# Node attention in a relational graph network: the weighing of an older node group is issued ahead of the first two edge sums

## The chip, the cores and the metric

The kernel runs on one core of a Trainium2 chip. The metric is the device time of one execution in microseconds (us). A core has TensorE (PE in the profile, its weight loads apart as PEld), VectorE (DVE), ScalarE (ACT), GpSimd (POOL) and SyncE (SP), which run side by side, each in the order of its own instruction list, and meet through semaphores.

## The reference

Two graph layers over 6250 nodes and 200000 edges (sorted by destination), with a residual and a layer norm behind each. The change is in the second layer:

```python
transformed = jnp.einsum('ni,rio->rno', x, W) + b[:, None, :]
msgs = transformed[edge_types, src]
agg = jnp.zeros((N_REL, num_nodes, D_OUT), x.dtype).at[edge_types, dst].add(msgs)
s = jnp.transpose(agg, (1, 0, 2))
qkv = s @ in_proj_w.T + in_proj_b
q, k, v = jnp.split(qkv, 3, axis=-1)
...
scores = jnp.einsum('nrhd,nshd->nhrs', q, k) / np.sqrt(hd)
probs = jax.nn.softmax(scores, axis=-1)
attn = jnp.einsum('nhrs,nshd->nrhd', probs, v).reshape(num_nodes, N_REL, D_OUT)
attended = attn @ attn_out_w.T + attn_out_b
aggregated_output = attended.mean(axis=1)
out = (aggregated_output + x[:, :D_OUT]) @ proj_w.T + proj_b
```

Every node has 6 sums (one for each relation) of 256 numbers, and attends over its own 6 sums with 4 heads; the mean over the 6 then goes through two projections.

## The kernel before

Four phases follow one another; the last, `relate_mix_phase`, holds the change and takes the span from about 2900 us to the end. In it a node group is 21 nodes, that is 126 rows (21 nodes by 6 relations); there are 300 groups, in 25 units of 12. Two pieces of work run interlaced, in turns:

- the edge sums. 1875 chunks of 128 gathered rows are each summed into 126 rows by one product with a one-hot matrix: `sums`, L1927, a float32 product of 128 rows, 126 stationary columns and 256 moving columns, which the profile shows as two weight loads and two matmuls. It goes to one of 3 PSUM banks `rm_pa`; VectorE adds it up (`rm_acc`, L2278) and frees the bank. SP stores finished groups to memory (`agg_rows`), from where ScalarE's queue loads them again as `rm_st` and `rm_srow`.
- the attention of group v, some 20 groups behind the sums, spread over several turns.

The loop body is a unit of 12 turns, x = 0 to 11 (`frame`), unrolled; a hardware loop runs units 1 to 22, and units 0, 23 and 24 are written out. In turn v (`turn`, in TensorE's block) TensorE is given, in this order:

1. `scores(v)`: two bf16 matmuls that lay down the mask (L1950), then q times k for 4 heads (L1958). Each product has 64 rows, so two stand in the array at a time, in its upper and its lower half of rows.
2. the first two edge sums.
3. `weigh(v - 2)` (L1985, `rm_pm`): for each head, the softmax divisors spread over a group matrix (`rm_gd`, 32 columns) times the exponentials `rm_pr`. The four products write partitions 0, 32, 64 and 96 of one tile, so they stand side by side in four strips of 32 columns of the array. It waits for `gd_done` (VectorE, a turn earlier) and `u_done` (ScalarE's copy of `gather(v - 4)`, since all of it shares the bank `rm_pm`).
4. in turns x = 3, 4 and 5 one part of the node projections of the unit before (`nodes`: L2018 with 64 stationary columns, L2025 and L2029, L2034).
5. `queries_keys` (L1940) for a group 4 turns ahead, two more sums, in some turns (x = 1, 2, 6, 7, 10, 11) a transpose `turn_rows` (L1973), then `turn_shares(v - 2)` (L1992), the other two or three sums, and `gather(v - 3)` (L2003).

ScalarE has in each turn: `rm_kp` copies (L2193), DMA issues, the 4 exponentials (L2094) of `exps(v)`, `copy_shares` (L2115, the result of `weigh`), `copy_qk` (L2103), `copy_rows` (L2109), `copy_gt` (L2121, the result of `turn_shares`) and `copy_u` (L2128, the result of `gather`). Once a unit, at the end of turn x = 6, it takes a square root, which loads its function table twice (L2135, L2094). VectorE has in each turn: the maxima of the scores (L2297), their scaling (L2305), the divisors (L2311, L2315), its 6 or 7 adds (L2278) and every fifth chunk five one-hot tiles (L2268).

`turn_shares` waits for `copy_shares`, which stands behind `exps(v)`, which waits for VectorE's maxima of `scores(v)`. `gather` waits for `copy_gt`. Sums go on until v = 279; in the last 20 turns there are none, so `weigh` follows `scores` there with nothing between them.

Of the kernel before, what the change touches and what calls it, by code (L numbers as in the profile page):

```python
# [39 lines left out]
SBW = 12  # L40
# [55 lines left out]
def past(i, n):  # L96

    return not isinstance(i, int) or i >= n
# [1543 lines left out]
def relate_mix_phase(nc, a, out, t):  # L1642


    with ExitStack() as ctx:
# [6 lines left out]
        AHEAD, WEIGH, GATHER, NODE = 4, 2, 3, 3  # L1652
# [136 lines left out]
        def chunks(k, r):  # L1789

            if not relating(k, r):
                return []
            return [(k * CHUNKS + q, q) for q in range(first_chunk(r), first_chunk(r + 1))]

        def another(i):
            return not (isinstance(i, int) and i >= NU - 1)

        def ahead(i, x):

            return (i, x + AHEAD) if x < SBW - AHEAD else (i + 1, x + AHEAD - SBW)  # L1800

        with nc.Block() as block:
# [88 lines left out]
            def _(eng):  # L1891
# [19 lines left out]
                def places(k, todo):  # L1911

                    if todo:
                        regs = nc.values_load_multi_w_load_instructions(
                            place[0:1, bass.ds(todo[0][0], len(todo))], engines=[mybir.EngineType.PE], min_val=0,
                            max_val=XR - 1, skip_runtime_bounds_check_because=why)[1]
                        for (c, q), reg in zip(todo, regs):
                            at[q] = reg

                def sums(k, c, q):  # L1920

                    if q % 5 == 0:
                        eng.wait_ge(hot, k * (CHUNKS // 5) + q // 5 + 1)
                        eng.wait_ge(kept, k * (CHUNKS // 5) + q // 5 + 1)
                    if past(c, BANKS):
                        eng.wait_ge(acc_done, c - BANKS + 1)
                    eng.matmul(p_a[q % BANKS][0:WR, 0:D], oh[:, q % OR, :],  # L1927
                               xg[:, bass.ds(at[q], 1), :].rearrange("p g c -> p (g c)"), start=True, stop=True
                               ).then_inc(summed, 1)

                def queries_keys(i, j):

                    c, piece = j % 4, j // 4
                    n = i * 12 + j
                    if c == 0:
                        eng.wait_ge(xt_done, i * 6 + 2 * piece + 2)
                    if past(n, 1):
                        eng.wait_ge(qk_done, n)
                    for k in range(2):
                        mm = eng.matmul(p_q[:, 0:QP], wt[:, k, c, :], xt[piece][:, k, :],  # L1940
                                        start=(k == 0), stop=(k == 1))
                    mm.then_inc(qk_ps, 1)

                def scores(v, i, x):

                    if past(v, 1):
                        eng.wait_ge(pr_done, v)
                    for e in range(2):

                        eng.matmul(p_sc[e][0:WR, 0:2 * WR], t.ident_b[0:WR, 0:WR], mask[:, :],  # L1950
                                   start=True, stop=False)
                    if x % 4 == 0:
                        eng.wait_ge(qk_done, i * 12 + x + 4)
                    at = slice(WR * x, WR * x + WR)
                    for b in range(2):
                        for e in range(2):
                            rows = slice(HD * e, HD * e + HD)
                            mm = eng.matmul(p_sc[e][0:WR, WR * b:WR * b + WR], qk[rows, b, at],  # L1958
                                            qk[rows, 2 + b, at], start=False, stop=(b == 1))
                            if b == 1:  # L1960
                                mm.then_inc(sc_ps, 1)

                def turn_rows(i, piece, k):

                    n = i * 6 + piece * 2 + k
                    if k == 0:
                        eng.wait_ge(st_in[piece], i * 16 + 16)
                    if past(n, 1):
                        eng.wait_ge(xt_done, n)
                    if piece == 0 and k == 0 and past(i, 2):  # L1970
                        eng.wait_ge(g_done, i * 3 - 3)
                    for w in range(4):
                        mm = eng.transpose(p_row[:, WR * w:WR * w + WR], st[piece][:, w, P * k:P * k + P],  # L1973
                                           t.ident[0:WR, 0:WR])
                    mm.then_inc(xt_ps, 1)

                def weigh(v, x):

                    eng.wait_ge(gd_done, v + 1)
                    if past(v, 2):  # L1980
                        eng.wait_ge(u_done, v - 1)
                    elif past(v, 1):
                        eng.wait_ge(gt_done, 1)
                    for h in range(H):
                        mm = eng.matmul(p_m[32 * h:32 * h + 32, 0:WR], gd[x % 4][:, h, :], pr[x % 4][:, h, :],  # L1985
                                        start=True, stop=True)
                    mm.then_inc(shr_ps, 1)

                def turn_shares(v):

                    eng.wait_ge(shr_done, v + 1)
                    eng.transpose(p_m[0:WR, 0:P], shr[:, :], t.ident[:, :]).then_inc(gt_ps, 1)  # L1992

                def gather(v, i, x):

                    last = isinstance(v, int) and v + 1 >= NV
                    eng.wait_ge(gt_done, v + 1 if last else v + 2)
                    if last:
                        eng.wait_ge(u_done, v)
                    if x % 4 == 0:  # L2000
                        eng.wait_ge(srow_in[x // 4], i * 16 + 16)
                    for k in range(2):
                        mm = eng.matmul(p_m[:, GT * k:GT * k + GT], srow[:, x, P * k:P * k + P],  # L2003
                                        gt[x % 2][:, :], start=True, stop=True)
                    mm.then_inc(u_ps, 1)
# [33 lines left out]
                def turn(k, r, i, x):  # L2039
                    todo = chunks(k, r)  # L2040
                    if i is None or x == 0:
                        places(k, todo)
                    if i is None:
                        for c, q in todo:
                            sums(k, c, q)
                        if x >= SBW - AHEAD:
                            queries_keys(*ahead(-1, x))
                        if x in TURNS and TURNS[x][0]:
                            turn_rows(0, *TURNS[x][1:])
                        return  # L2050
                    v = i * SBW + x
                    scores(v, i, x)
                    for c, q in todo[0:2]:
                        sums(k, c, q)
                    if past(v, WEIGH):
                        weigh(v - WEIGH, (x - WEIGH) % SBW)
                    if NODE <= x < NODE + 3 and past(i, 1):
                        eng.wait_ge(xt_done, i * 6 + 6)
                        nodes(i - 1, x - NODE)
                    if x < SBW - AHEAD or another(i):  # L2060
                        queries_keys(*ahead(i, x))
                    if x + 1 < SBW:
                        places(k, chunks(k, r + 1))
                    for c, q in todo[2:4]:
                        sums(k, c, q)
                    if x in TURNS and (TURNS[x][0] == 0 or another(i)):
                        turn_rows(i + TURNS[x][0], *TURNS[x][1:])
                    if past(v, WEIGH):
                        turn_shares(v - WEIGH)
                    for c, q in todo[4:]:  # L2070
                        sums(k, c, q)
                    if past(v, GATHER):
                        gather(v - GATHER, i - (x < GATHER), (x - GATHER) % SBW)

                each(eng, turn)
                for v in range(NV, NV + GATHER):
                    if v - WEIGH < NV:
# [421 lines left out]
```

## Time and profile before

| | |
|---|---|
| median of 3 runs | 5349.74 us (5348.49 to 5350.64) |
| the profiled execution | 5356.95 us, its span 5355.2 us |
| PE busy, whole span | 4815.6 us, 90% |
| DVE, ACT, POOL busy | 3986.7 (74%), 2693.9 (50%), 3454.2 us (65%) |
| granted TensorE clock, mean | 0.968 of full |

The span is that of the hardware profiler for one execution; 1.75 us of the execution's time lie around it. Busy times of a matmul overlap those of its neighbours in the timeline, so lengths of work are best read from one start to the next, or from the chain of waits, which counts each stretch once.

### The profile page before, as it was taken

The numbers are of one execution on the slowest core, as the hardware profiler recorded it, in microseconds if no ns is written. First come the engines' busy times: TensorE is split into PE (matmuls) and PEld (weight loads), VectorE is DVE, ScalarE is ACT, GpSimd is POOL, SyncE is SP. The second block draws the span as 40 slices with busy tenths as digits, with TensorE's granted clock in tenths as the row PEclk, the third lists the DMA queues.
The fourth block names the chain that finished last, engine by engine and source line by source line (L and its number), as shares of the span: only waits on it lengthen the run. The fifth ranks groups of instructions, "written<-read, shape, count | busy, mean of one in ns | idle before, by whom it ended". The sixth has DMA issues, their size and how long they took to land. (4 is left out here: it accounts for less than half of the span.)

```text
span 5355.2 us, 146966 instructions
## 1 busy us (share of the span) xinstructions
PE 4815.6 (90%) x41807; PEld 3575.1 (67%) x41808; DVE 3986.7 (74%) x12071; ACT 2693.9 (50%) x9241; POOL 3454.2 (65%) x3691
## 2 busy tenths in 40 slices
PE   8769888888888889888996799999999999999997
PEld 4458788777777778786453466666666666666664
DVE  6548888888888888887775677777777777777772
ACT  5546666666666666665220144444444444444444
POOL 4457777777777777775444777666666666666640
PEclk9989999999999999999998899999999999999998
DMA  7688888888888888886565455555545554554530
GB/s 203 179 241 245 250 249 252 251 251 249 251 250 251 251 252 248 249 243 188 201 223 165 142 164 150 149 147 144 153 141 153 143 152 141 149 147 144 152 105 29
DMA packets 559363, 1023.65 MB, mean 191 GB/s; under 512 B 83128, under 2 KB 345356, under 8 KB 559058
## 3 DMA queue, kind: packets, MB, share of 16 engines
q0 software_dynamic: 221936, 681.82, 43.9%
q1 hardware_dynamic: 209112, 190.72, 11.5%
q10 hardware_dynamic: 128074, 148.80, 9.6%
q14 instruction: 200, 1.64, 0.1%
q8 instruction: 41, 0.67, 0.1%
HBM read 883.11 MB, written 141.11 MB: 191 GB/s over the span
## 5 line engine op out<-in xcount | busy, mean ns | idle before, releaser
L949 POOL DMA_INDIRECT at_kv<-kv_rows,at_idx x1760 | 1674.5, 951 | 576.9 <-issue 477.3
L1882 POOL DMA_INDIRECT rm_xg<-tx_rows,rm_src x1568 | 1491.2, 951 | 739.0 <-issue 369.0
L2278 DVE SCALAR_TENSOR_TENSOR rm_acc<-rm_acc,rm_kp,rm_pa 126x256 f32<-126x256 f32 x1875 | 898.7, 479 | 433.2 <-PE rm_pa L1927 311.8
L1927 PE MATMUL rm_pa<-rm_xg,rm_oh 128*126 x3750 | 1017.8, 397 | 65.6 <-ACT rm_kp L2193 34.8
L1927 PEld LDWEIGHTS rm_pa<-rm_xg,rm_oh 128*126 128x126 f32 x3750 | 652.4, 190 | 345.7 <-issue 246.9
L1057 PE MATMUL at_p_s<-at_hot,at_own 128*64 128x128 f32 x7040 | 731.7, 286 | 20.8 <-ACT at_own L1126 17.7
L1060 PE MATMUL at_p_s<-at_kt,at_own 128*64 128x128 f32 x7040 | 709.5, 280 | 0.0
L1045 PE MATMUL at_p_k<-g_ident,at_kv 128*128 128x128 f32 x3520 | 476.5, 279 | 250.6 <-DMA at_kv<-kv_rows,at_idx 233.8
L1225 DVE SCALAR_TENSOR_TENSOR at_acc<-at_acc,at_fac,at_p_o 128x129 f32<-128x129 f32 x1760 | 612.4, 348 | 63.7 <-ACT at_fac L1139 14.2
L1126 ACT ACTIVATE at_own<-at_rec 128x256 f32 x1760 | 585.8, 407 | 131.5 <-issue 116.0
L1133 ACT ACTIVATE at_ex<-at_p_s,at_ntop 128x128 f32<-128x128 f32 x1760 | 501.8, 367 | 281.0 <-DVE at_ntop L1207 279.0
L2094 ACT ACTIVATE rm_pr<-rm_psc,rm_ntop 126x126 f32<-126x126 f32 x1200 | 422.9, 365 | 416.1 <-DVE rm_ntop L2305 218.2
L1045 PEld LDWEIGHTS at_p_k<-g_ident,at_kv 128*128 128x128 f32 x3520 | 396.7, 143 | 291.6 <-issue 243.5
L1940 PE MATMUL rm_pq<-rm_xt,rm_wt 128*128 128x504 f32 x1200 | 584.6, 610 | 0.0
L1057 PEld LDWEIGHTS at_p_s<-at_hot,at_own 128*64 128x64 f32 x7040 | 441.1, 141 | 99.2 <-issue 92.9
L1077 PE MATMUL at_p_o<-at_kv,at_pt 128*64 128x129 f32 x7040 | 471.9, 276 | 4.1 <-DVE at_pt L1192 3.3
L1060 PEld LDWEIGHTS at_p_s<-at_kt,at_own 128*64 128x64 f32 x7040 | 466.9, 142 | 0.0
L1109 ACT ACTIVATE at_kt<-at_p_k,at_bk 128x512 f32<-128x512 f32 x440 | 303.6, 690 | 324.0 <-PE at_p_k L1045 190.0
L1199 DVE TENSOR_REDUCE at_cmax<-at_p_s 128x4 f32<-128x512 f32 x440 | 301.6, 685 | 219.2 <-PE at_p_s L1060 218.0
L1077 PEld LDWEIGHTS at_p_o<-at_kv,at_pt 128*64 128x64 f32 x7040 | 398.7, 138 | 23.7 <-issue 14.9
L2268 DVE TENSOR_SCALAR rm_oh<-g_iota,rm_rw 128x126 f32<-128x126 f32 x1875 | 407.6, 298 | 0.0
L1187 DVE TENSOR_SCALAR at_kt<-at_p_k,at_bk 128x512 f32<-128x512 f32 x440 | 326.5, 742 | 40.3 <-PE at_p_k L1045 40.0
(310 smaller groups left out, 6751.2 us busy)
## 6 DMA issues: line engine op xcount, KB each, us to landing
at_row<-rows ACTq DMA_DIRECT2D x440, 128.0 KB
agg_rows<-rm_acc SPq DMA_DIRECT2D x300, 126.0 KB
rm_st<-agg_rows ACTq DMA_DIRECT2D x75, 504.0 KB
rm_srow<-agg_rows ACTq DMA_DIRECT2D x75, 504.0 KB
tx_rows<-up_tx SPq DMA_DIRECT2D x49, 768.0 KB, 3.6
at_kv<-kv_rows,at_idx POOLq DMA_INDIRECT x1760
rm_xg<-tx_rows,rm_src POOLq DMA_INDIRECT x1568
sums<-at_acc SPq DMA_DIRECT2D x196, 64.5 KB
```

Source lines behind the costliest of these rows:

```text
L949: eng.indirect_dma_start(out=kv[j][:, c, 16:16 + KV], out_offset=None, in_=t.kv, in_offset=bass.IndirectOffsetOnAxis(ap=idx[:, o:o + 1], a ...
L1045: mm = eng.transpose(p_k[k][:, c * P:c * P + P], kv[j][:, c, KAT + P * k:KAT + P * k + P], t.ident[:, :])
L1057: eng.matmul(p_s[j % 2][64 * k:64 * k + 64, at], own[:, o, P + 64 * k:P + 64 * k + 64], hot[j % 2][:, at], start=True, stop=False)
L1060: mm = eng.matmul(p_s[j % 2][64 * k:64 * k + 64, at], own[:, o, 64 * k:64 * k + 64], kt[j % 2][:, k, c, :], start=False, stop=True)
L1077: mm = eng.matmul(p_o[b][64 * k:64 * k + 64, VE * (c % 2):VE * (c % 2) + VE], pt[j % 2][:, c, 64 * k:64 * k + 64], kv[j][:, c, VAT[k]:VAT[ ...
L1126: ins = act(own[:, o, :], rec[:, bass.ds(held["slots"][k], 1), :].rearrange("p a c -> p (a c)"), ACT.Copy)
L1133: ins = act(ex[j % 4][:, c, :], p_s[j % 2][:, P * c:P * c + P], ACT.Exp, bias=ntop[j % 2][:, c:c + 1])
L1225: v.scalar_tensor_tensor(acc[:, o, :], acc[:, (o - 1) % ACCS, :], fac[j % 4][:, c:c + 1], p_o[c // 2][:, VE * (c % 2):VE * (c % 2) + VE], ...
L1882: eng.indirect_dma_start(out=xg[:, g % XR, :], out_offset=None, in_=t.tx, in_offset=bass.IndirectOffsetOnAxis(ap=of[:, g:g + 1], axis=0),) ...
L1927: eng.matmul(p_a[q % BANKS][0:WR, 0:D], oh[:, q % OR, :], xg[:, bass.ds(at[q], 1), :].rearrange("p g c -> p (g c)"), start=True, stop=True ...
L1940: mm = eng.matmul(p_q[:, 0:QP], wt[:, k, c, :], xt[piece][:, k, :], start=(k == 0), stop=(k == 1))
L2278: v_.scalar_tensor_tensor(acc[:, q % AR, :], acc[:, (q - 1) % AR, :], kp[0:WR, q % AR:q % AR + 1], p_a[q % BANKS][0:WR, 0:D], ALU.mult, AL ...
```

## The change

In TensorE's turn the call of `weigh`, with its condition, moves from behind the first two sums to directly behind the scores. Nothing is added or removed, and the other engines' lists stay as they are.

```diff
@@ -2050,10 +2050,10 @@
                         return
                     v = i * SBW + x
                     scores(v, i, x)
+                    if past(v, WEIGH):
+                        weigh(v - WEIGH, (x - WEIGH) % SBW)
                     for c, q in todo[0:2]:
                         sums(k, c, q)
-                    if past(v, WEIGH):
-                        weigh(v - WEIGH, (x - WEIGH) % SBW)
                     if NODE <= x < NODE + 3 and past(i, 1):
                         eng.wait_ge(xt_done, i * 6 + 6)
                         nodes(i - 1, x - NODE)
```

## Rows read from the trace of the kernel before

**Rows 1.** The page, part 1: busy time, share and instructions of each engine.
```profile
PE 4815.6 (90%) x41807; PEld 3575.1 (67%) x41808; DVE 3986.7 (74%) x12071; ACT 2693.9 (50%) x9241; POOL 3454.2 (65%) x3691
```

**Rows 2.** Busy time by stretch, PE alone: stretch, length, PE busy, granted clock, DMA share, GB/s.
```profile
3700.00:4200.00 500.00, 485.51 (x2929) 1.00 0.51 146
...
sum 2000.00, PE 1934.58; mean PE 483.65
```

**Rows 3.** The page, part 4: shares of the span in the chain that ended last.
```profile
PE rm_pa L1927 13%; PE rm_pq L1940 8%; PE rm_psc L1958 3%; PE rm_pm L2003 2%; DVE rm_acc L2278 2%; PE rm_pm L1985 1%; ACT rm_pr L2094 1%; PE rm_prow L1973 1%; DVE rm_oh L2268 1%; PE rm_psc L1950 1%; PE rm_prow L2025 1%; PE rm_prow L2034 1%; PE rm_prow L2018 1%; PE rm_pm L1992 1%; POOL rm_xg L1882 1%
```

**Rows 4.** Timeline, PE matmuls, turn x = 10: start us, us, engine, line, tiles, count.
```profile
4048.61 0.71 PE L1958 MATMUL rm_psc<-rm_qk 64*126 64x126 f32 x8
4049.25 1.13 PE L1927 MATMUL rm_pa<-rm_xg,rm_oh 128*126 x4
4050.31 0.42 PE L1985 MATMUL rm_pm<-rm_pr,rm_gd 126*32 126x126 f32 x8
4050.66 1.96 PE L1940 MATMUL rm_pq<-rm_xt,rm_wt 128*128 128x504 f32 x4
4052.46 1.03 PE L1927 MATMUL rm_pa<-rm_xg,rm_oh 128*126 x4
...
4055.62 0.71 PE L1958 MATMUL rm_psc<-rm_qk 64*126 64x126 f32 x8
```

**Rows 5.** The chain in order of time, turns x = 3, 5, 6: start, us, piece.
```profile
3995.62 1.90 PE rm_prow L2018 x16
...
4013.60 1.92 PE rm_prow L2034 x8
4015.52 1.69 PE rm_pq L1940 x4
4017.21 0.86 PE rm_pa L1927 x4
...
4021.72 1.89 PE rm_pq L1940 x4
```

**Rows 6.** Timeline, PE matmuls, one of the last 20 turns, without sums.
```profile
5243.62 0.71 PE L1958 MATMUL rm_psc<-rm_qk 64*126 64x126 f32 x8
5244.26 0.42 PE L1985 MATMUL rm_pm<-rm_pr,rm_gd 126*32 126x126 f32 x8
5244.61 1.96 PE L1940 MATMUL rm_pq<-rm_xt,rm_wt 128*128 128x504 f32 x4
```

**Rows 7.** Waits, 3200 to 5200 us: waiter, releaser: us in total, times, longest.
```profile
PEld rm_pm L1985 <- issue: 87.1, 260, 0.7
...
PEld rm_pm L1992 <- ACT rm_shr L2115: 51.3, 71, 1.7
...
PE rm_pm L1992 <- ACT rm_shr L2115: 21.5, 22, 1.3
...
PEld rm_prow L2018 <- issue: 4.3, 22, 0.2
```

**Rows 8.** Timeline, weight loads of turn_shares, turns x = 6, 7, 8; idle in brackets.
```profile
4024.63 0.14 PEld L1992 LDWEIGHTS rm_pm<-g_ident,rm_shr 128*126 128x126 f32 x1
...
4031.66 0.14 PEld L1992 LDWEIGHTS rm_pm<-g_ident,rm_shr 128*126 128x126 f32 x1
...
4038.90 0.14 PEld L1992 LDWEIGHTS rm_pm<-g_ident,rm_shr 128*126 128x126 f32 x1 [0.47 <-ACT rm_shr L2115]
```

**Rows 9.** Timeline, ScalarE, turns x = 6 and x = 10.
```profile
4024.08 0.29 ACT L2115 ACTIVATE rm_shr<-rm_pm 128x126 f32<-128x126 f32 x1
...
4026.85 1.28 ACT L2135 ACT_TABLE_LOAD   x1
...
4055.52 0.32 ACT L2128 ACTIVATE rm_ut<-rm_pm 128x168 f32<-128x168 f32 x1 [0.76 <-PE rm_pm L2003]
```

**Rows 10.** Timeline, VectorE, turns x = 10 and x = 0.
```profile
4050.63 1.06 DVE L2278 SCALAR_TENSOR_TENSOR rm_acc<-rm_acc,rm_kp,rm_pa 126x256 f32<-126x256 f32 x2
...
4067.14 0.75 DVE L2297 TENSOR_REDUCE rm_top<-rm_psc 126x2 f32<-126x252 f32 x2 [2.56 <-issue]
```

## The prediction

> **What bounds the kernel now.** I read the engines' busy times first: TensorE leads with 90% of the span, VectorE follows with 74% [rows 1]. An average over stages says little, so next comes the busy time by stretch. In the last stage, from 3200 to 5200 us, TensorE is busy for 1934.58 of 2000 us, at the full granted clock (1.00, the 2.4 GHz level) [rows 2]. The whole chain of waits names TensorE's lines of that stage first: the sums with 13% of the span, the queries and keys with 8% [rows 3]. So time taken out of TensorE's list there shortens the run, wherever the list does not then wait for something else. The third look is therefore at single turns, to see what TensorE's order costs it and where in a turn it waits.
>
> **What the order costs, from start to start.** In turn x = 10 the scores start at 4048.61, two sums at 4049.25, weigh at 4050.31, queries and keys at 4050.66 and the next two sums at 4052.46 [rows 4]. So the pieces take 0.64, 1.06, 0.35 and 1.80 us. The same two sums take only 0.86 us in the chain where they follow a full-width product [rows 5]. They cost 0.20 more behind the scores, and the row of the queries and keys shows the same surcharge: 1.89 us behind weigh, 1.69 behind L2034, which is full-width [rows 5]. The full-width product that comes first behind a group in half rows (scores) or in column strips (weigh) pays 0.20 us. The weight loads show why: weigh's load stands idle for 87.1 / 260 = 0.33 us in each of 260 turns, put down to issue, so to no semaphore [rows 7]. TensorE does not prepare a product of one layout of the array under a product of the other.
>
> The present order is half rows (scores), full (sums), strips (weigh), full (rest): two returns to full width. The new one is half rows, strips, full: one. Term by term:
> - Scores, then weigh directly: this pair runs already in the last 20 turns. There weigh starts 0.64 us behind the scores, and the queries and keys 0.35 us behind weigh [rows 6], exactly as with the sums in between. Cost of the move: 0.
> - The two sums now pay their 0.20 surcharge behind weigh instead of behind the scores. Weigh to sums does not occur in the trace; weigh to three other full-width groups does (1.92 for L2034's eight passes, whose bare time is 8 x 0.215 = 1.72; 1.89 against 1.69 for L1940) [rows 5], so I take 0.20. Difference: 0.
> - The group behind the sums then follows a full-width product, as L1940 does behind L2034, and loses its surcharge: -0.20 us. The start-to-start rows put the weakest value at half of that, since the queries and keys read 1.80 there against 1.69 in the chain [rows 4, 5]; a benefit beyond 0.20 has no row. So the price is -0.10 to -0.20, and I take -0.20, as the chain counts each stretch once.
> - Turn x = 3 is the exception. There `nodes` begins with products of 64 stationary columns, a third layout, which take 1.90 us for 16 passes behind weigh and whose first load already waits [rows 5, 7]. Sums to 64 columns is again a change of layout; as many changes remain as before: five and five. Bounds 0 and -0.20; I take 0, because no change of layout in these rows is free.
>
> The Trainium skill bears on this twice. "TensorEngine Tiling (Array Packing)", Key Properties, says that changing the tiling mode drains TensorE; by that rule the turn goes from four changes to three, and the trace agrees in sign. Against the change speaks "TensorE: Matmul & The Clock Gate", Part 3, which says that weight loads overlap running matmuls only where the row group differs. By it a full-width load could not hide under full-width sums and the load half of the gain would be missing. The trace decides against it: four passes of the sums take 0.86 us with their four loads inside.
>
> **In how many turns it reaches the end.** Weigh and sums both stand in turns v = 2 to 279, 278 of them. Later in its turn TensorE may wait for the shares at L1992, which come from ScalarE behind the exponentials of this turn's scores. The distance from scores to shares does not depend on the order changed here, so where L1992 already waits, the 0.20 us only lengthens that wait. The waits list has 71 + 22 = 93 such waits for 260 turns [rows 7]. By turn of the unit:
> - x = 8 waits 0.47 us (load at 4038.90) [rows 8]: VectorE comes late to the maxima there, and its delay starts from the sums behind the L1992 of the turn before. x = 9 waits the same way, behind ScalarE's DMA issues, and x = 0 behind VectorE's restart at the loop's head, 2.56 us of issue [rows 10]. No gain.
> - x = 7: the load at 4031.66 has no idle ahead, but the shares come only just in time, because of the two table loads that begin at 4026.85 [rows 8, 9]. The slack is about nil, so no gain.
> - x = 6: the shares are there at 4024.08 + 0.29 = 4024.37, the load starts at 4024.63 [rows 8, 9]. Slack 0.26, less about 0.05 for the signal: 0.21, just enough. Full gain.
> - x = 1, 2, 4, 5, 10, 11: the shares are ready 1.3 us or more ahead. Full gain.
>
> That makes seven gaining kinds of turn. Over v = 2 to 279 they come to 23 + 24 + 23 x 5 = 162; the fifth turn of the first unit waits and goes, three turns of the first and last units with slack join: 164. The sum is 164 x 0.20 = 32.8 us. The profiled execution took 5356.95 us, so it would take 5324; that is 7.2 us above the median of the runs, and I take the saving off the median: 5349.74 - 32.8 = 5316.9 us.
>
> **What hides the costs.** The first two sums start 0.35 us later. They would be done some 1.6 us after the scores' start, and VectorE's first add comes at 4050.63, 2.02 us after it [rows 4, 10]: hidden, with 0.4 us to spare; without that cover each turn would lose up to 0.35 us. Weigh's own waits move forward: `gd_done` is a turn old; `u_done` comes from ScalarE's copy, over at 4055.52 + 0.32 = 4055.84, or 0.22 us after that turn's scores began [rows 4, 9], and weigh starts at 0.64. Margin 0.42 us. Behind a weigh that waits stand the two sums and all of TensorE's turn, and VectorE's adds wait for those. The move passes no DMA; POOL's gathers wait for the sums' release, which comes 0.35 us later for two chunks of a turn and 0.20 earlier for the others.
>
> **Rivals.**
> - A, half price: only the 0.10 of the start-to-start rows is saved, because of waits and address registers that the next group takes in. 164 x 0.10 = 16.4: 5333 us. For it: the 1.80 reading. Against: the chain's 1.69, in about one turn a unit.
> - B, fewer turns: the slack at x = 6 is too thin, and the loop's restart (x = 11 into x = 0) is tied to something other than the work's end. 46 turns go: 118 x 0.20 = 23.6: 5326 us.
> - C, more: the 64-column group gains too, and x = 0 gets part of it since VectorE reaches the loop's end sooner: (164 + 24 + 21) x 0.20 = 41.8: 5308 us.
> - D, no change: VectorE and ScalarE, not TensorE, set the length of a unit, and the waits at x = 7, 8, 9 and 0 take all of it back: 5350 us. For it: 93 waits. Against: these waits start from events that move with the scores, and VectorE is 74% busy.
> - E, slower: weigh waits for `u_done`. It decides from the point where the copy's signal comes more than 0.42 us later than its recorded end; beyond 0.62 us the wait costs more than the 0.20 saved. With the signal 0.8 us behind (scores and weigh no longer touch), a turn loses 0.38 - 0.20 = 0.18: 164 x 0.18 = +29.5, 5379 us. Against it: in the last 20 turns the same order shows 0.64 [rows 6].
>
> **How the numbers follow.** Chances: the forecast 0.52, A 0.14, B 0.13, C 0.08, D 0.07, E 0.06. The range goes from C to a little above A, for A together with lost turns: 118 x 0.10 = 11.8, 5338. So 5307 to 5338, which leaves out D, E and some tails. A measurement here can tell about 0.2% (10.7 us) from no change. Faster by more than that: the forecast, A, B and C, 0.87; D and the edge of A give 0.07 for within; 0.06 for slower.
>
> **What would show it.** Right: in the timeline weigh follows the scores by 0.64, the sums follow weigh by 0.35, and in the chain the queries and keys fall from 1.89 to 1.69 while the sums keep 1.06; weigh's idle of 0.33 us ahead of its load is gone; turns x = 1, 2, 4, 5, 6, 10 and 11 are shorter by 0.20, x = 3, 7, 8, 9 and 0 are not, and the waits for the shares grow by 0.20. Wrong: 1.80 or more for the queries and keys start to start with sums ahead (A), a new wait ahead of weigh (E), longer turns at x = 7 to 9 (D), or 64-column products that lose their surcharge (C).

## The result and the profile after

| | before | changed kernel |
|---|---|---|
| median | 5350.57 us (8 runs) | 5320.52 us (8 runs, 5311.33 to 5324.5) |
| ratio to before | | 0.994 (95% interval 0.9929 to 0.9951) |
| the profiled execution | 5356.95 us | 5316.57 us |

The kernel is 30 us faster, 0.6%. The two profiled executions differ by 40.4 us, but not all of that is the change's. This view lists one line, L1958, the products of the scores; it gives the count, the shortest, median and longest, and the first and the last start:

```profile
L1958 PE MATMUL rm_psc<-rm_qk x2400: 269/271/573, 3044.3 to 5281.1; 64*126 64x126 f32 x185
```

In the profile before, the same line runs from 3051.6 to 5321.4 us. So 7.3 us were already gained when the first scores started, ahead of everything that the change touches; that is the scatter between two executions. From the first scores to the last it took 2269.8 us before and 2236.8 us now: 33.0 us, which is the change's share in these two executions.

The page, part 1, of the changed kernel, which answers to [rows 1]:

```profile
PE 4771.9 (90%) x41807; PEld 3599.5 (68%) x41808; DVE 3988.4 (75%) x12071; ACT 2689.5 (51%) x9241; POOL 3457.3 (65%) x3691
```

TensorE is busy for 44 us less with the same number of instructions; the others do the same work as before. A stretch of the busy times and the whole chain's line, against [rows 2, 3]:

```profile
3700.00:4200.00 500.00, 484.50 (x2973) 1.00 0.52 150
```

```profile
PE rm_pa L1927 13%; PE rm_pq L1940 7%; PE rm_psc L1958 3%; PE rm_pm L2003 2%; ACT rm_pr L2094 2%; PE rm_pm L1985 1%; DVE rm_acc L2278 1%; PE rm_prow L1973 1%; PE rm_psc L1950 1%; POOL rm_xg L1882 1%; PE rm_pm L1992 1%; PE rm_prow L2018 1%; DVE rm_oh L2268 1%; PE rm_prow L2025 1%; PE rm_prow L2034 1%
```

The clock is granted in full as before. 2973 matmuls start in the 500 us where there were 2929; the queries and keys (L1940) fall from 8% to 7% of the span. TensorE is still the bound. Now the turn x = 10 that [rows 4] show, in the timeline of TensorE's matmuls:

```profile
4028.29 0.71 PE L1958 MATMUL rm_psc<-rm_qk 64*126 64x126 f32 x8
4028.92 0.42 PE L1985 MATMUL rm_pm<-rm_pr,rm_gd 126*32 126x126 f32 x8
4029.28 1.13 PE L1927 MATMUL rm_pa<-rm_xg,rm_oh 128*126 x4
4030.24 1.85 PE L1940 MATMUL rm_pq<-rm_xt,rm_wt 128*128 128x504 f32 x4
4031.93 1.03 PE L1927 MATMUL rm_pa<-rm_xg,rm_oh 128*126 x4
...
4035.10 0.71 PE L1958 MATMUL rm_psc<-rm_qk 64*126 64x126 f32 x8
```

From start to start: scores 0.63, weigh 0.36, sums 0.96, queries and keys 1.69. Before it was 0.64, 1.06 (sums), 0.35 (weigh), 1.80. The turn takes 4035.10 - 4028.29 = 6.81 us where it took 7.01. The chain of waits says the same, and shows x = 3 as well (start, us, piece):

```profile
4028.36 0.64 PE rm_psc L1958 x8
4028.99 0.35 PE rm_pm L1985 x8
4029.35 1.06 PE rm_pa L1927 x4
4030.41 1.69 PE rm_pq L1940 x4
...
4065.94 1.06 PE rm_pa L1927 x4
4067.00 1.90 PE rm_prow L2018 x16
4068.90 1.89 PE rm_pq L1940 x4
```

The idle ahead of weigh's load, 87.1 us in 260 turns before [rows 7], is gone (the list of waits from 3200 to 5200 us):

```profile
PEld rm_pm L1985 <- issue: 0.2, 1, 0.2
```

The sums keep 1.06 us, now behind weigh. The queries and keys, which stand behind sums now, have lost their 0.20: 1.69 against 1.89 [rows 5]. In x = 3 the products of 64 columns take 1.90 behind the sums, as they did behind weigh, and the queries and keys behind them keep 1.89.

The lengths of the 12 turns, from one start of the scores to the next in the timeline, each a mean over 19 of the 25 units (the first two and the last ones left out):

| turn x | 0 | 1 | 2 | 3 | 4 | 5 | 6 | 7 | 8 | 9 | 10 | 11 | unit |
|---|---|---|---|---|---|---|---|---|---|---|---|---|---|
| before | 7.69 | 6.93 | 6.93 | 8.99 | 9.00 | 8.12 | 7.02 | 7.42 | 6.82 | 7.93 | 7.01 | 8.71 | 92.56 |
| after | 7.69 | 6.74 | 6.73 | 8.99 | 8.80 | 7.93 | 6.83 | 7.36 | 6.82 | 7.87 | 6.81 | 8.49 | 91.05 |

Where the 0.20 us of the other turns went is to be read from the weight loads of `turn_shares` (L1992), here of x = 6 to 9, with one load of the sums at x = 8, against [rows 8]:

```profile
4004.37 0.14 PEld L1992 LDWEIGHTS rm_pm<-g_ident,rm_shr 128*126 128x126 f32 x1
...
4011.40 0.14 PEld L1992 LDWEIGHTS rm_pm<-g_ident,rm_shr 128*126 128x126 f32 x1 [0.17 <-ACT rm_shr L2115]
...
4017.85 0.29 PEld L1927 LDWEIGHTS rm_pa<-rm_xg,rm_oh 128*126 128x126 f32 x2 [0.32 <-issue]
4018.62 0.14 PEld L1992 LDWEIGHTS rm_pm<-g_ident,rm_shr 128*126 128x126 f32 x1 [0.47 <-ACT rm_shr L2115]
...
4026.22 0.14 PEld L1992 LDWEIGHTS rm_pm<-g_ident,rm_shr 128*126 128x126 f32 x1 [1.47 <-ACT rm_shr L2115]
```

x = 7 now has an idle of 0.17 us that it did not have. x = 9 waits 1.47 us. x = 8 shows 0.47 as before, because TensorE now waits one sum earlier: the load at 4017.85 stands 0.32 us idle, and behind it is VectorE's first add of the turn, which starts at 4017.24 and frees the bank; the two sums take 1.21 us there and took 1.03 before. The shares come 4.92 us behind the scores as before, and nothing is gained. Averaged over 20 units, the idle ahead of this fourth sum grows from 0.14 to 0.36 us at x = 8, which is the whole saving. At x = 0 the fourth sum stands idle too, about 1 us in both kernels, behind the loop's restart on VectorE, so what is saved ahead of it does not reach the shares. Over all: between 3200 and 5150 us L1992 waited 69.5 us for the shares in 252 turns before, and 81.6 us in 257 turns after:

```profile
  ACT rm_shr L2115: 81.6, 104
```

### The profile page after: what moved, and what is told of

The parts are those of the page before. It is cut to its first block and busy times, and to the rows that moved or that the text cites. A ratio compares the mean times of both kernels' runs of the same rounds, so it can differ in the third digit from the quotient of the medians.

```text
span 5314.8 us, 146966 instructions
## 1 busy us (share of the span) xinstructions
PE 4771.9 (90%) x41807; PEld 3599.5 (68%) x41808; DVE 3988.4 (75%) x12071; ACT 2689.5 (51%) x9241; POOL 3457.3 (65%) x3691
## 5 line engine op out<-in xcount | busy, mean ns | idle before, releaser
L1940 PE MATMUL rm_pq<-rm_xt,rm_wt 128*128 128x504 f32 x1200 | 562.7, 592 | 0.0
```

## The experiments

The theory: a full-width product that comes first behind products in half rows or strips takes 0.20 us more; the change saves one such return to full width in a turn, and this reaches the end only where TensorE does not wait for the shares afterwards. The rivals: that weigh is issued sooner is what pays; that every moved turn pays alike; that nothing depends on weigh's own wait. The kernel before, run again beside these edits, took 5352.74 us (21 runs) beside the first four and 5353.9 us (15 runs) beside the last four; the ratios are to it.

**Weigh between the two sums.** Edit:

```diff
                     scores(v, i, x)
+                    for c, q in todo[0:1]:
+                        sums(k, c, q)
                     if past(v, WEIGH):
                         weigh(v - WEIGH, (x - WEIGH) % SBW)
-                    for c, q in todo[0:2]:
+                    for c, q in todo[1:2]:
                         sums(k, c, q)
```

> Weigh stands between the first and the second sum of a turn, so it is issued earlier than before the change (by one sum, 0.43 us), but TensorE still returns to full width twice in a turn (behind the scores and behind weigh). Theory (each return to full width costs 0.20 us, and nothing else changes): no gain, 5350 us, like the kernel before, and the 12 turns of a unit keep their lengths of before (6.93 us for x = 1 and x = 2, 7.01 for x = 10). Rival (what pays is that weigh is issued sooner): half of the gain of the changed kernel, 5335 us.

Measured: 5358.9 us, ratio 1.0012 to before (interval 1.0003 to 1.0021). No gain at all, against the rival's 5335. The unit takes 92.86 us: x = 1, 2, 4, 5, 6 and 10 keep the lengths of before to 0.01 us. The chain in turn x = 3:

```profile
3986.28 0.64 PE rm_psc L1958 x8
3986.92 0.63 PE rm_pa L1927 x2
3987.55 0.35 PE rm_pm L1985 x8
3987.90 0.63 PE rm_pa L1927 x2
3988.53 1.90 PE rm_prow L2018 x16
3990.43 1.89 PE rm_pq L1940 x4
```

One sum takes 0.43 us and here each takes 0.63: both pay 0.20. That the kernel is slower than before, by 6 us, was not expected, and x = 3 explains most of it: there the second sum stands between weigh and the products of 64 columns and makes one change of layout and one return more than before. This turn takes 9.18 us in place of 8.99, and 23 x 0.19 = 4.4 us (the first unit has no `nodes`). x = 0, behind the loop's restart, takes 7.87 against 7.69; it scatters from unit to unit (7.42 to 8.37 in the kernel before), and I leave it open.

**Only the waiting turns, only the free turns.** Edits, the tuple being (0, 3, 7, 8, 9) in the first and (1, 2, 4, 5, 6, 10, 11) in the second:

```diff
                     scores(v, i, x)
-                    if past(v, WEIGH):
+                    if past(v, WEIGH) and x in (0, 3, 7, 8, 9):
                         weigh(v - WEIGH, (x - WEIGH) % SBW)
                     for c, q in todo[0:2]:
                         sums(k, c, q)
+                    if past(v, WEIGH) and x not in (0, 3, 7, 8, 9):
+                        weigh(v - WEIGH, (x - WEIGH) % SBW)
```

> Weigh is ahead of the sums only in the turns x = 0, 3, 7, 8 and 9 of a unit, where TensorE waits for the shares later in the turn (or, x = 3, meets products of 64 stationary columns), and behind them in the seven others. Theory: these turns give nothing, 5350 us; their waits for the shares grow by 0.20 us. Rival (every moved turn gives the same): 116 of 278 turns, so 30 x 116 / 278 = 12.5 us, 5338 us.

> The other part alone: weigh is ahead of the sums in x = 1, 2, 4, 5, 6, 10 and 11, behind them in the rest. Theory: the whole gain of the changed kernel, 5320 us. Rival (every moved turn gives the same): 162 of 278 turns, so 17.5 us, 5333 us. If the theory holds here and in the run of the waiting turns, the two parts add up to the whole.

Measured: 5352.9 us for the waiting turns (ratio 1.0001, interval 0.9992 to 1.001) and 5324.35 us for the free ones (ratio 0.9948, interval 0.9935 to 0.9962). The rival's 5338 and 5333 both miss. The units take 92.56 and 91.14 us, against 92.56 before and 91.05 for the whole change. Between 3200 and 5150 us the waits of L1992 for the shares are, in the kernel with the waiting turns:

```profile
  ACT rm_shr L2117: 83.2, 110
```

and in the kernel with the free turns:

```profile
  ACT rm_shr L2117: 70.6, 86
```

They grow from 69.5 to 83.2 us where only the waiting turns are moved, and stay where only the free ones are. So the part of the saving that these turns make lies in these waits.

**Weigh ahead of the scores.** Its products stand between the mask and the scores. Edit:

```diff
                                    start=True, stop=False)
+                    if past(v, WEIGH):
+                        weigh(v - WEIGH, (x - WEIGH) % SBW)
                     if x % 4 == 0:
                         eng.wait_ge(qk_done, i * 12 + x + 4)
...
                     scores(v, i, x)
-                    if past(v, WEIGH):
-                        weigh(v - WEIGH, (x - WEIGH) % SBW)
```

> Weigh is issued between the two mask products and the products of the scores. The layouts of the array in a turn are full, strips, half rows, full: as many changes as in the changed kernel, one return to full width. But the copy of gather that frees the bank ends 0.22 us behind the point where the scores began, so now weigh has to wait. Theory: a wait of 0.28 us (0.22 plus a signal of 0.06) ahead of weigh in each turn; it costs in the free turns and in x = 3: 5320 + 0.28 x 188 = 5373 us, slower than before the change. Rival (only the number of layout changes counts, the wait is hidden): 5320 us.

Measured: 5399.74 us, ratio 1.0086 (interval 1.0072 to 1.01). The timeline of TensorE's matmuls at x = 10 (weigh is L1987 here, the scores L1960):

```profile
3969.50 0.38 PE L1950 MATMUL rm_psc<-rm_mask,g_ident_b 126*126 126x252 bf16 x2
3970.16 0.42 PE L1987 MATMUL rm_pm<-rm_pr,rm_gd 126*32 126x126 f32 x8 [0.28 <-ACT rm_ut L2128]
3970.51 0.71 PE L1960 MATMUL rm_psc<-rm_qk 64*126 64x126 f32 x8
3971.15 1.13 PE L1927 MATMUL rm_pa<-rm_xg,rm_oh 128*126 x4
```

The sign and the idle are those of the theory: the idle of 0.28 us is there, put down to the copy of gather. The size is not: 79 us more than the changed kernel, where 53 were expected. From the mask to the next group it is 0.66 us in place of 0.31, so the wait costs 0.35 and not 0.28 from start to start, since the idle is counted from the modelled end of the mask's products. x = 1, 2, 4, 5, 6 and 10 are 0.34 to 0.36 longer, x = 3 and x = 0 by 0.44 and 0.48, while x = 11 is not longer: the weigh behind it stands behind the loop's restart and has no idle. A unit is longer by 3.16 us, or 73 us over 23 units. The last 20 turns, which I had left out, pay as well: from the scores of v = 280 to those of v = 299 it is 135.1 us in place of 123.7, 11 us. Weigh's wait is real, and its margin of 0.4 us behind the scores is what keeps the changed order free of it.

**Weigh twice.** The bare price of weigh. The second set computes nothing new. Edit:

```diff
-                    for h in range(H):
+                    for h in (0, 1, 2, 3, 0, 1, 2, 3):
                         mm = eng.matmul(p_m[32 * h:32 * h + 32, 0:WR], gd[x % 4][:, h, :], pr[x % 4][:, h, :],
```

> The changed kernel with the four products of weigh issued twice in a row (the second four write the same values again). The second set has no change of layout ahead of it, so it shows the bare price of weigh: two passes of 126 columns in four strips at once, some 0.21 us, where weigh costs 0.35 with the change of layout ahead of it. Theory: the time from weigh to the sums goes from 0.35 to 0.56 us; it reaches the end in the seven free turns of a unit and in x = 3 (188 turns) and in part in x = 7: 5320 + 0.21 x 188 = 5360 us. The first two sums then start 0.56 us later than before the change, and VectorE's adds should still not wait for them. Rival (weigh's price is all products, 0.35 us for each set): 5386 us.

Measured: 5361.58 us, ratio 1.0015 (interval 1.0006 to 1.0025). In the chain:

```profile
3996.02 0.64 PE rm_psc L1958 x8
3996.66 0.57 PE rm_pm L1985 x16
3997.23 1.06 PE rm_pa L1927 x4
3998.29 0.85 PE rm_prow L2025 x4
```

0.57 against 0.35: the second set costs 0.22 us, the first 0.13 more. I put the 0.13 down to entering the strips; no run separates it from other costs of a group's start. The seven free turns and x = 3 are 0.19 to 0.22 us longer, x = 8 and 9 by 0.03 to 0.04, x = 7 by 0.01, x = 0 by 0.13. The first two sums start 0.57 us later than in the kernel before, and still nothing else moves: the cover of VectorE's maxima holds for that too.

**A better order.** Two more moves, alone and together. Behind weigh at x = 3 stand the products of 64 columns; at x = 7, 8, 9 and 0 one more sum stands ahead of `turn_shares`, to fill the wait. Edits:

```diff
                         weigh(v - WEIGH, (x - WEIGH) % SBW)
+                    if x == NODE and past(i, 1):
+                        eng.wait_ge(xt_done, i * 6 + 6)
+                        nodes(i - 1, x - NODE)
                     for c, q in todo[0:2]:
                         sums(k, c, q)
-                    if NODE <= x < NODE + 3 and past(i, 1):
+                    if NODE < x < NODE + 3 and past(i, 1):
```

```diff
+                    early = 5 if x in (7, 8, 9, 0) else 4
+                    for c, q in todo[4:early]:
+                        sums(k, c, q)
                     if past(v, WEIGH):
                         turn_shares(v - WEIGH)
-                    for c, q in todo[4:]:
+                    for c, q in todo[early:]:
                         sums(k, c, q)
```

> The changed kernel, and in turn x = 3 the products with 64 stationary columns stand directly behind weigh, ahead of the first two sums, so that they too share one return to full width. Theory: x = 3 falls from 8.99 to 8.79 us, 24 x 0.20 = 4.8 us, 5316 us. Rival (strips of 32 to strips of 64 needs something else than sums to strips, or the longer delay of the first two sums, 1.9 us more, makes VectorE late): x = 3 keeps 8.99 or gets longer, 5320 us or more.

> The changed kernel, and in the waiting turns x = 7, 8, 9 and 0 one more sum stands ahead of turn_shares, so that TensorE works while the shares are made. Theory (in these turns the change's 0.20 us went into the wait for the shares): x = 7 gives 0.20, x = 8 and x = 9 some 0.24 each (0.43 out of the wait, 0.19 back in a new wait for the copy ahead of gather), x = 0 nothing, since that sum waits for VectorE there: 22 x 0.68 = 15 us, 5305 us. Rival (VectorE or ScalarE set the length of these turns in any order): 5320 us.

> The last two together: nodes behind weigh at x = 3, one more sum ahead of turn_shares at x = 7, 8, 9 and 0. Theory: the gains add, 5320 - 4.8 - 15 = 5300 us. Rival (VectorE, busy for three quarters of the time, becomes the bound): 5310 us or more.

| kernel | median | ratio to before | turns that changed against the changed kernel |
|---|---|---|---|
| nodes behind weigh | 5318.84 | 0.9932 (0.9918 to 0.9945) | x = 3: 8.99 to 8.81 |
| sum ahead of the shares | 5297.92 | 0.9898 (0.9883 to 0.9914) | x = 7: 7.36 to 7.07, x = 8: 6.82 to 6.69, x = 9: 7.87 to 7.36 |
| both | 5293.16 | 0.9884 (0.9869 to 0.99) | x = 3: 8.99 to 8.82, and the three |

The first move's median is 1.7 us below the changed kernel's; by the ratios to the kernel before (0.9932 against 0.994) it is about 4 us. Both are too little to tell from no change; the turn x = 3 shows the gain, to 0.02 us as expected. In the timeline of the kernel with both moves it reads:

```profile
4058.07 0.71 PE L1958 MATMUL rm_psc<-rm_qk 64*126 64x126 f32 x8
4058.71 0.42 PE L1985 MATMUL rm_pm<-rm_pr,rm_gd 126*32 126x126 f32 x8
4059.06 1.97 PE L2018 MATMUL rm_prow<-rm_ut,rm_wt 128*64 128x252 f32 x16
4060.96 1.13 PE L1927 MATMUL rm_pa<-rm_xg,rm_oh 128*126 x4
4061.93 1.85 PE L1940 MATMUL rm_pq<-rm_xt,rm_wt 128*128 128x504 f32 x4
```

The queries and keys take 4061.93 to 4063.62, 1.69, in this turn too. The second move gave 22.6 us where 15 were expected, by the medians and by the ratios alike; x = 9 gave 0.51 and not 0.24, x = 7 gave 0.29 and not 0.20, x = 8 only 0.13, x = 0 nothing, as expected. I had set the path from the shares to gather at 0.71 us; the row of x = 9 shows it (from 4110.02 to 4110.74, 0.72), but also that what stood there before was 4027.57 - 4026.22 = 1.35 us, not 0.95: in x = 9 of the changed kernel, the row of its weight loads below, the loads of the two sums start 0.38 us behind that of `turn_shares` and not 0.18 as in x = 8. These 0.20 us are most of the 0.27 by which x = 9 gave more. Of x = 8 less came back than expected, because its fifth sum waits for VectorE as the fourth does. In the kernel with both moves VectorE's five adds of that turn start at 4101.12, 0.56 us apart, so the first two are done at about 4101.7 and 4102.2 us, and the loads of the fourth and the fifth sum start right behind:

```profile
4101.12 2.82 DVE L2284 SCALAR_TENSOR_TENSOR rm_acc<-rm_acc,rm_kp,rm_pa 126x256 f32<-126x256 f32 x5
4101.73 0.29 PEld L1927 LDWEIGHTS rm_pa<-rm_xg,rm_oh 128*126 128x126 f32 x2 [0.40 <-issue]
4102.32 0.29 PEld L1927 LDWEIGHTS rm_pa<-rm_xg,rm_oh 128*126 128x126 f32 x2 [0.29 <-issue]
```

The row of the sums' loads at x = 9 in the changed kernel:

```profile
4026.60 0.73 PEld L1927 LDWEIGHTS rm_pa<-rm_xg,rm_oh 128*126 128x126 f32 x4 [0.24 <-issue]
```

The timeline of TensorE's matmuls at x = 9 in the kernel with both moves:

```profile
4107.92 1.46 PE L1927 MATMUL rm_pa<-rm_xg,rm_oh 128*126 x6
4110.02 0.33 PE L1992 MATMUL rm_pm<-g_ident,rm_shr 128*126 128x128 f32 x1 [0.64 <-ACT rm_shr L2121]
4110.21 0.69 PE L1927 MATMUL rm_pa<-rm_xg,rm_oh 128*126 x2
4110.74 0.66 PE L2003 MATMUL rm_pm<-rm_gt,rm_srow 126*128 126x84 f32 x4
```

With both moves the kernel takes 5293.16 us, 27 us less than the changed kernel by the medians, 30 us by the ratios, and 1.2% less than before. Waits for the shares between 3200 and 5150 us are 42.0 us, from 81.6.

## Why the prediction was right

Forecast 5316.9 us, measured 5320.52: a saving of 30.0 us where 32.8 were worked out.

- What bounds the kernel: TensorE's order in the last stage. Right; every edit of that order moved the time by what it did to TensorE's turn.
- The price of a return to full width, 0.20 us. Right: the chain shows 1.69 for the queries and keys in place of 1.89, and the two ends of my bound can be told apart. Rival A took the start-to-start 1.80 for the queries and keys; it misses a second part of 0.10 that start to start is booked with the sums (1.06 before, 0.96 after). Both together are the 0.20.
- Scores then weigh costs nothing: right, 0.64 and 0.35 us in the turns with sums as in the last 20 [rows 6].
- x = 3 gains nothing: right, 8.99 us before and after. The run with weigh between the sums confirms the count from the other side. This agrees with the rule of the Trainium skill, "TensorEngine Tiling (Array Packing)", Key Properties, that a change of tiling mode drains the engine: each turn here that has one change of layout less, and does not wait afterwards, is shorter by 0.18 to 0.22 us, and the one that has one more (x = 3 with weigh between the sums) is longer by 0.19. Changes of layout and returns to full width fall and rise together in these orders, so no run says which of the two is the one to count. The rule of the Trainium skill, "TensorE: Matmul & The Clock Gate", Part 3, that weight loads overlap only across different row groups, would have kept the load ahead of the queries and keys in the open; the 1.69 us decide against it for full-width products behind full-width products.
- The seven gaining turns: right for x = 1, 2, 4, 5, 6, 10 and 11, which gave 0.19 to 0.22 us each. x = 6 kept its gain with 0.07 us left between the shares and the load, so the slack of 0.21 was read rightly, and it is used up. x = 7 and 9 gave 0.06 in the mean, near the nothing that I took, x = 8 and x = 0 nothing.
- The waits for the shares: not as said. They were to grow by 0.20 us at x = 7, 8, 9 and 0. Averaged over 20 units the idle ahead of L1992 grew by 0.17 at x = 9 and 0.12 at x = 7, and by 0.02 or less at x = 8 and x = 0, where the saving ends ahead of the fourth sum, which waits for VectorE. That these turns gain nothing was right; of two of them the place was not.
- The sum: 1.51 us a unit against the 1.40 worked out, and 33.0 us between the first and the last scores in the profiles. The medians give 30.0 and the interval of the ratio 26 to 38 us; 32.8 lies within it, and nothing here says that three microseconds were lost in one place.
- The hidden costs: right. VectorE's first add in turn x = 10 starts at 4030.38, 2.09 us behind the scores (2.02 before), and waits for no sum.
- Rival E, the wait ahead of weigh: the margin was there, and one run took it away. Its place and its idle of 0.28 us were right. Its price in that run was undersized, as told above. Rivals B, C and D did not come about: x = 6 and 11 gained, x = 0 and 3 did not, and the waiting turns gave nothing back.

## What to carry to other kernels

Where small products are packed into half rows or strips of TensorE's array, put such groups next to each other in its list: what costs is the change of layout (here 0.20 us for coming back to full width), not how far apart the groups stand. Then look, turn by turn, at where the engine waits afterwards. A saving ahead of a wait for another engine is lost there, and the same wait tells where other work should stand: one sum moved into it gave 23 us, where the change itself gave 30.

## What was not expected of the hardware

- The way into the strips is cheaper than the way back to full width: weigh takes 0.35 us behind the scores and behind the sums alike and its second set 0.22, a difference of 0.13 us, while the full-width group behind it pays 0.20.
- A wait on TensorE can cost more than its idle. From a `turn_shares` that did not wait to the sums behind it the timeline has 0.11 us (4033.23 to 4033.34); from one that waited it has 0.19 at x = 8 and 0.39 at x = 9 (4026.22 to 4026.61), the last two pairs of rows being these:

```profile
4018.62 0.33 PE L1992 MATMUL rm_pm<-g_ident,rm_shr 128*126 128x128 f32 x1
4018.81 1.12 PE L1927 MATMUL rm_pa<-rm_xg,rm_oh 128*126 x4
...
4026.22 0.33 PE L1992 MATMUL rm_pm<-g_ident,rm_shr 128*126 128x128 f32 x1 [1.06 <-ACT rm_shr L2115]
4026.61 1.12 PE L1927 MATMUL rm_pa<-rm_xg,rm_oh 128*126 x4
```

Filling the wait with one sum at x = 9 gave 0.51 us where 0.24 were expected. With both moves the distance at x = 9 is 0.19 too (4110.02 to 4110.21). What holds the loads back for longer where nothing fills the wait was not tried.
- Two executions of the same phases ahead of the change differed by 7.3 us at the first scores, more than several of the effects measured here; the lengths of turns tell such effects where the whole span does not.
